# Mixture-of-experts loop: fp32 up weights on row halves, down by token halves, half as many turns

**Trace summary.** One profiled execution on the slowest core, in us unless ns is written; L12 is line 12 of the kernel. 1 busy time (PEld: TensorE's weight loads), 2 busy tenths in 40 slices (PEclk: granted clock), 3 DMA queues, 4 the chain that ended last, 5 costly groups with the idle time before them and its releaser, 6 DMA issues.

```text
span 904.4 us, 16583 instructions
## 1 busy us (share of the span) xinstructions
PE 801.3 (89%) x4403; PEld 540.5 (60%) x4403; DVE 595.0 (66%) x1392; ACT 535.6 (59%) x999; POOL 558.6 (62%) x574
## 2 busy tenths in 40 slices
PE   6959698884399999999999999999999999999624
PEld 3723267564266666666666666666666668888523
DVE  5966587898565666666666656566666666665546
ACT  5825344434166666666666666666666666666376
POOL 3420017777777777777777777777777774444551
PEclk9959898897599999999999999999999999999955
DMA  8740024343345554444545454544544467777196
GB/s 199 134 80 0 0 75 148 105 138 131 126 129 168 146 154 145 141 151 134 155 131 161 127 164 130 156 147 138 150 135 157 128 203 235 227 237 225 42 351 206
DMA packets 75202, 133.64 MB, mean 148 GB/s; under 512 B 15989, under 2 KB 48942, under 8 KB 75152
## 3 DMA queue, kind: packets, MB, share of 16 engines
q1 hardware_dynamic: 55952, 111.83, 40.8%
q0 software_dynamic: 19200, 21.28, 8.5%
HBM read 99.67 MB, written 29.71 MB: 143 GB/s over the span
## 4 chain that ended last, share of the span: by engine, by line
PE 79%; DVE 10%; ACT 5%; issue 3%; DMA 1%; POOL 1%; DVEq 0%; ACTq 0%; SPq 0%; POOLq 0%
PE bank L1364 40%; PE bank L1378 21%; PE bank L1266 4%; ACT y_and_rows L740 3%; PE bank L1343 3%; PE bank L1390 3%; PE bank L1280 2%; PE bank L1285 1%; PE bank L1206 1%; PE bank L1211 1%; DVE stats L986 1%; ACT quant_tmp L647 1%; PE bank L1222 1%; PE bank L1320 1%; DVE y_and_rows L842 0%
## 5 line engine op out<-in xcount | busy, mean ns | idle before, releaser
L549 POOL DMA_INDIRECT expert_rows<-y_and_rows,slot_all x256 | 250.2, 977 | 153.9 <-DVE slot_all L1019 76.1
L1137 DVE TENSOR_TENSOR conv_all<-conv_all,bank 128x512 f32<-128x512 f32 x340 | 227.2, 684 | 168.2 <-ACT conv_all L707 151.1
L707 ACT ACTIVATE conv_all<-bank 128x512 f32<-128x512 f32 (+1 forms) x408 | 243.8, 598 | 145.7 <-PE bank L1364 141.8
L1364 PE MATMUL bank<-xT_hi_lo,w 128*128 128x512 f32 (+1 forms) x748 | 293.0, 392 | 1.9 <-issue 1.9
L1364 PE MATMUL bank<-xT_lo_hi,w 128*128 128x512 f32 (+1 forms) x748 | 279.8, 374 | 0.0
L1364 PEld LDWEIGHTS bank<-xT_hi_lo,w 128*128 128x128 f32 x748 | 141.1, 189 | 74.2 <-issue 52.0
L1378 PE MATMUL bank<-conv_all,w 128*64 128x512 f32 (+1 forms) x680 | 178.4, 565 | 0.0
L559 POOL DMA_INDIRECT result_rows<-result_rows,dest_all x128 | 126.7, 990 | 58.4 <-issue 37.9
L1364 PEld LDWEIGHTS bank<-xT_lo_hi,w 128*128 128x128 f32 x748 | 141.4, 189 | 22.0
L559 POOL DMA_INDIRECT result_rows<-conv_all,dest_all x80 | 79.1, 989 | 37.2 <-issue 22.3
L1378 PEld LDWEIGHTS bank<-conv_all,w 128*64 128x64 f32 x680 | 51.5, 136 | 78.9 <-issue 75.3
(11 more groups left out here) (259 smaller groups left out, 1057.2 us busy)
## 6 DMA issues: line engine op xcount, KB each, us to landing
w<-expert_w SPq DMA_DIRECT2D x68, 704.0 KB
w<-expert_w SPq DMA_DIRECT2D x68, 192.0 KB
conv_all<-expert_rows SPq DMA_DIRECT2D x56, 132.0 KB
expert_w<-w_stacked SPq DMA_DIRECT2D x8, 704.0 KB
w_split<-expert_w SPq DMA_DIRECT2D x6, 704.0 KB
w_stacked<-expert_w SPq DMA_DIRECT2D x6, 704.0 KB
x_all<-in_x SPq DMA_DIRECT2D x16, 256.0 KB, 4.1
x_all<-y_and_rows POOLq DMA_DIRECT2D x16, 256.0 KB, 4.3
```

The costliest lines, as they stand in the source:

```text
L549: nc.gpsimd.indirect_dma_start(xs, bass.IndirectOffsetOnAxis(ap=slot_all[:, s, k * GH + g:k * GH + g + 1], axis=0), rows_all[:, s, g, :], ...
L707: nc.scalar.activation(sbuf[k % 3][0:m, :], h1_ps[k % 3][0:m, :], ACT.Silu).then_inc(silu_rdy, 1)
L1137: V.tensor_tensor(hbuf[k][0:m, :], sbuf[k % 3][0:m, :], h3, ALU.mult).then_inc(mul_rdy, 1)
L1364: ins = mm(ps[k % 3][:, rows_], wbuf[i][u][:, 128 * c:128 * c + 128], xT[p][u][:, rows_], start=p == 0, stop=p == 1)
```

**Starting point.**

- time, median of 3 runs: 909.76 us
- profiled execution, its own time: 906.14 us
- its span: 904.4 us
- mean granted TensorE clock: 0.932
- TensorE matmul busy: 801.3 us (89%)
- VectorE busy: 595.0 us (66%)
- GpSimd busy: 558.6 us (62%)
- ScalarE busy: 535.6 us (59%)

**Reference program.**

```python
x = x + conv_block(layernorm_over_channels(x))        # two masked, quantised 3x3 convolutions
t = to_tokens(x)                                      # 16384 x 64
flat = layernorm(t)
probs = softmax(flat @ router_w.T)
topk_probs, topk_idx = top_k(probs, 2)                # then normalised to gates
h1 = einsum('nc,ehc->neh', flat, w1)
h3 = einsum('nc,ehc->neh', flat, w3)
h = silu(h1) * h3                                     # hidden size 682
y = einsum('neh,ech->nec', h, w2)
out = t + einsum('ne,nec->nc', gates, y)              # the two chosen experts only
```

**Change tried.** The up weights stay plain fp32. w1 blocks lie on partitions 0 to 63 and w3 blocks on partitions 64 to 127, so that each up matmul contracts over 64 partitions, and the rows are copied to both halves of `xT`. The tail of w1 and w3 is done by token halves, each on one row half. Down runs by token halves that write the two column halves, where before even and odd hidden blocks wrote them and were added afterwards. Rows and results are turned in pairs, two turns each in place of four, and the two groups of turns lie together after up. VectorE no longer splits weights or rows. `ROWS_PER_TILE` goes from 3.8 to 4.5.

```diff
-    ROWS_AHEAD, ROWS_PER_TILE = 100, 3.8
+    ROWS_AHEAD, ROWS_PER_TILE = 100, 4.5
...
-    WST = (2 * HT + 1) * 128
+    WST = KT * 128
...
-        wr = sb("w13_rows", [128, 2, HT, C])
-        wt = sb("w13_tail", [128, C])
+        wr = sb("w13_rows", [128, HT, 2, C])
+        wt = sb("w13_tail", [128, 2, C])
...
-        wsp = sb("w13_split", [128, 2 * HT + 1, 2, C], F32R)
-        wstk = sb("w13_stacked", [128, WST], F32R)
...
-        wbuf = [[sb(f"w13_{u}", [128, WST], F32R)[:, :] for u in range(2)]]
+        wbuf = [[sb(f"w13_{u}", [128, WST])[:, :] for u in range(2)]]
...
+        wbuf.append([sb("w13_second", [128, WST])[:, :], wstk[:, :]])
         w2buf.append([yb[:, u * KT * C:(u + 1) * KT * C].rearrange("p (k c) -> p k c", k=KT) for u in range(2)])
...
         dest_all = sb("dest_all", [128, NT, 4], I32)
-        xT = [[sb(f"xT_{p}_{u}", [128, T], F32R) for u in range(2)] for p in ("hi_lo", "lo_hi")]
+        xT = [sb(f"xT_{u}", [128, T]) for u in range(2)]
         yk = [[t[:, p * GP * C:(p + 1) * GP * C] for p in range(NP)] for t in (yb, cb)]
...
             def copy_xT(j, u):
                 act.wait_ge(xt_rdy, j + 1)
-                nc.scalar.activation(xT[0][u][:], turn_ps[:], ACT.Copy)
-                nc.scalar.activation(xT[1][u][0:C, :], turn_ps[C:2 * C, :], ACT.Copy)
-                nc.scalar.activation(xT[1][u][C:2 * C, :], turn_ps[0:C, :], ACT.Copy).then_inc(xt_sb, 1)
+                for h in range(2):
+                    for t in range(2):
+                        ins = nc.scalar.activation(xT[u][C * h:C * h + C, TH * t:TH * t + TH],
+                                                   turn_ps[C * t:C * t + C, 0:TH], ACT.Copy)
+                ins.then_inc(xt_sb, 1)
             def copy_y(j, u):
                 act.wait_ge(w2_rdy, KT // 2 * j + KT // 2 + 2)
-                act.wait_ge(ro_rdy, j + 1)
-                nc.scalar.activation(ysb[u], y_ps[:], ACT.Copy).then_inc(y_sb, 1)
+                act.wait_ge(xt_rdy, j + 1)
+                nc.scalar.activation(ysb[u], y_ps[:, 0:TH], ACT.Copy).then_inc(y_sb, 1)
             def tile(j, v, two, first=False, last=0):
...
-                    dve.wait_ge(w_in, 64 * p + 64)
-                    V.tensor_copy(wsp[:, 0:2 * HT, 0, :], wr_)
-                    V.tensor_copy(wsp[:, 2 * HT, 0, :], wt[:]).then_inc(ws_rdy, 1)
-
-                def low(n):
-                    def work():
-                        dve.wait_ge(ws_rdy, 2 * p + 1)
-                        a = slice(4 * n, min(4 * n + 4, 2 * HT))
-                        ins = V.tensor_tensor(wsp[:, a, 1, :], wr_[:, a], wsp[:, a, 0, :].bitcast(F32), ALU.subtract)
-                        if 4 * n + 4 >= 2 * HT:
-                            V.tensor_tensor(wsp[:, 2 * HT, 1, :], wt[:], wsp[:, 2 * HT, 0, :].bitcast(F32), ALU.subtract
-                                            ).then_inc(ws_rdy, 1)
-                    return work
                 def norm_rows(u):
...
                 n = 4 >> two
                 for i in range(1 + two):
                     at = bass.ds(2 * j - 2 * NF + i if two else j, 1)
                     ins = V.tensor_scalar(second[u][:, n * i:n * i + n], xrow[u][:, n * i:n * i + n, C + 1],
                                           expert_of[:, two, at], float(TOK), ALU.not_equal, ALU.mult)
                 c(ins)
-                V.tensor_tensor(dest_all[:, bass.ds(j, 1), :].rearrange("p a g -> p (a g)"), second[u][:],
-                                xrow[u][:, :, C], ALU.add)
-                c(V.tensor_copy(hl[u][:, :, 0, :].bitcast(F32R), xr))
-                V.tensor_tensor(hl[u][:, :, 1, :], xr, hl[u][:, :, 0, :], ALU.subtract).then_inc(split_rdy, 1)
+                V.tensor_tensor(dest_all[:, j, :], second[u][:], xrow[u][:, :, C], ALU.add)
+                if j >= 2:
+                    dve.wait_ge(xt_rdy, j - 1)
+                V.tensor_copy(pairs_x[u].rearrange("p q (t c) -> p q t c", t=2),
+                              xrow[u][:, :, 0:C].rearrange("p (t q) c -> p q t c", t=2)).then_inc(split_rdy, 1)
...
-
-            def rows_out(j, v, r):
-
-                dve.wait_ge(ro_rdy, j + 3)
-                if not isinstance(j, int) or j >= RING:
+                    dve.wait_ge(xt_rdy, j + 3)
+                if j >= RING:
                     dve.wait_ge(y_out[v], 16 * (j - v - RING + 4))
-                V.tensor_reduce(yrow[r], turn_ps[:].rearrange("p (g h c) -> p g c h", g=4, h=2), AX.X,
-                                ALU.add).then_inc(yr_sb, 1)
+                V.tensor_copy(yrow[r].rearrange("p (t q) c -> p q t c", t=2),
+                              turn_ps[:, TH:T].rearrange("p (q t c) -> p q t c", q=2, t=2)).then_inc(yr_sb, 1)
...
-                        pe.wait_ge(wt_sb, 4 * p + 1)
-                    for t in range(4 * b, min(4 * b + 4, 2 * HT + 1)):
-                        ins = nc.tensor.transpose(w_bank(b)[:, 128 * (t % 4):128 * (t % 4) + 128],
-                                                  wsp[:, t, :, :].bitcast(F32).rearrange("p d c -> p (d c)"), ident[:])
-                    ins.then_inc(wt_ps, 1)
+                pe.wait_ge(w_in, 96 * p + 96)
+                if not isinstance(p, int) or p:
+                    pe.wait_ge(wt_sb, 3 * p)
+                for t in range(KT):
+                    to = w_bank(t // 4)[:, 128 * (t % 4):128 * (t % 4) + 128]
+                    rows_ = wr[:, t] if t < HT else wt[:]
+                    ins = nc.tensor.transpose(to, rows_.rearrange("p k c -> p (k c)"), ident[:])
+                    if t % 4 == 3 or t == HT:
+                        ins.then_inc(wt_ps, 1)
                 pe.wait_ge(w2_in, 16 * p + 16)
-                wait_apart(pe, wt_sb, 4 * p + 2)
...
-            def turn(j, u, first=False):
+            def turn(j, u):
                 pe.wait_ge(split_rdy, j + 3)
-                if not first:
-                    pe.wait_ge(yr_sb, j + 1)
-                for g in range(4):
-                    ins = nc.tensor.transpose(turn_ps[:, 128 * g:128 * g + 128],
-                                              hl[u][:, g, :, :].rearrange("p d c -> p (d c)"), ident[:])
-                ins.then_inc(xt_rdy, 1)
+                for q in range(2):
+                    ins = nc.tensor.transpose(turn_ps[:, 128 * q:128 * q + 128], pairs_x[u][:, q, :], ident[:])
+                return ins
+
+            def rows_out(j, u):
+
+                pe.wait_ge(y_sb, j + 2)
+                pe.wait_ge(yr_sb, j + 2)
+                for q in range(2):
+                    ins = nc.tensor.transpose(turn_ps[:, TH + 128 * q:TH + 128 * q + 128],
+                                              ysb[u][:, 128 * q:128 * q + 128], ident[:])
+                return ins
             def up(j, u, k, two=0):
...
                         pe.wait_ge(wt_in[1][u], (j - NF - u) * 16 + 32)
                     pe.wait_ge(xt_sb, j + 1)
                 pe.wait_ge(mul_rdy, n + 1)
-                if k < HT:
-                    parts = ((h1_ps, k, h1_rdy), (h3_ps, HT + k, h3_rdy))
-                else:
-                    parts = ((h1_ps, 2 * HT, h1_rdy),)
-                for ps, c, rdy in parts:
-                    for i in range(1 + two):
-                        rows_ = slice(TH * i, TH * i + (T >> two))
-                        for p in range(2):
-                            ins = mm(ps[k % 3][:, rows_], wbuf[i][u][:, 128 * c:128 * c + 128], xT[p][u][:, rows_],
-                                     start=p == 0, stop=p == 1)
-                    ins.then_inc(rdy, 1)
+                cols = slice(128 * k, 128 * k + 128)
+                for i in range(1 + two if k < HT else 1):
+                    for h, ps, rdy in ((0, h1_ps, h1_rdy), (1, h3_ps, h3_rdy)):
+                        half = slice(C * h, C * h + C)
+                        rows_ = slice(TH * i, TH * i + (T >> two)) if k < HT else slice(TH * h, TH * h + TH)
+                        w = wbuf[i if k < HT else h if two else 0][u]
+                        ins = mm(ps[k % 3][:, rows_], w[half, cols], xT[u][half, rows_], start=True, stop=True)
+                        if i == two or k == HT:
+                            ins.then_inc(rdy, 1)
             def down(j, u, k, two=0):
...
                 if k == 0:
                     pe.wait_ge(y_sb, j + 1)
                 wait_apart(pe, mul_rdy, KT * j + k + 5)
-                for e in range(1 + two):
-                    rows_ = slice(TH * e, TH * e + (T >> two))
-                    for i in range(k, k + 2):
-                        h = 64 * (i % 2)
-                        ins = mm(y_ps[h:h + 64, rows_], w2buf[e][u][:, i, :], hbuf[i][:, rows_],
-                                 start=i < 2 and e == 0, stop=i >= KT - 2 and e == two)
+                for i in range(k, k + 2):
+                    for e in range(2):
+                        ins = mm(y_ps[C * e:C * e + C, 0:TH], w2buf[e * two][u][:, i, :],
+                                 hbuf[i][:, TH * e:TH * e + TH], start=i == 0, stop=i == KT - 1)
```

(124 more changed lines are left out.)

31 lines of the change are left out of this document (9 added, 22 removed).

**Outcome.** The kernel now needs 4.4% less time.

| | before | after |
|---|---|---|
| time, median | 907.75 us (4 runs) | 867.66 us (4 runs, 866.77 to 872.37) |
| ratio after / before, 95% interval | | 0.9564 [0.9536, 0.9592] |
| span of the profiled execution | 904.4 us | 865.4 us |
| mean granted TensorE clock | 0.932 | 0.917 |

The account below looks back on a forecast made before the run. TensorE and GpSimd were taken to share the tile loop's bound; with TensorE done near 800 us, GpSimd's scatters would set the end at 808 to 811 us, an unchanged tail following: 909.8 - 48 gives 862 us, range 855 to 877.

Parts of the forecast that it names:

- Up on row halves: Up matmuls in TensorE's tile loop: at most 5.0 us a tile if the row halves overlap, from about 5.25.
- the strongest way to a slower kernel: Up in the tile loop: row halves don't overlap, a tile takes about 13 us, the kernel about 1,170 us; slower 0.09.
- Four turns of eight gone: TensorE's turns of rows and results in each tile: removing four of eight saves 0.4 us a tile.
- Down unchanged: Down matmuls in the tile loop: 12 records in 2.72 us a tile, which should not change.
- The loop starts about 10 us earlier: Start of the tile loop: VectorE no longer splits weights, so perhaps 10 us earlier; TensorE done near 800 us.
- GpSimd's 528 scatters set the end: GpSimd's row and result scatters: 528 at 1.289 us need 681 us, from 130 us to 811 us, or 808 us.
- GpSimd's floor: Earliest end of all GpSimd scatters, issued without a wait: 811 us, or 808 us at 1.275 us per row scatter.
- The end before at 857.6 us: End of the kernel before: result loads taken to start at 857.6 us, so the floor removes 47 to 50 us.
- Waits on rows cost nothing while GpSimd has a backlog: TensorE waiting for rows in the tile loop: claimed to add no time while GpSimd still has scatters to issue.
- The ring of 16 result buffers: Result buffers between TensorE and GpSimd: 16 should just hold TensorE's lead of about 15 tiles.
- The tail stays as it is: Work behind the last scatter, from the result loads on: claimed unchanged.

**Why the prediction was right on the time and wrong on what sets it.**

The forecast was 862 us with a range of 855 to 877, and 867.66 us came out. The main cause of the gain is TensorE's shorter tile: it is busy without a pause through the loop, before (260 to 840 us) and after (260 to 800 us), and a full tile fell from 8.88 to 8.25 us, a tile of two halves from 8.97 to 8.28 us. Over 56 and 12 tiles that is 56 x 0.63 + 12 x 0.69 = 44 us. The loop became 41.8 us shorter and the spans differ by 39.0 us. What else it needed is the faster interleaving of the row scatters (4.5 between the results of two tiles in place of 3.8): with the old rate put back the kernel took 888.7 us, so half of the gain was lost.

- **Up on row halves, at most 5.0 us a tile if the halves overlap: right.** It took 4.92 us where it had taken 5.27. With both products put on the same half it took 9.65 us and the kernel 1196 us, so the strongest way to a slower kernel that was named, halves that don't overlap, at about 1,170 us, was priced to 3%. No run changed up alone; that it saved 0.35 us a tile is read from the two traces.
- **Four turns of eight gone, 0.4 us a tile less: right in kind, a little large.** Four turns cost 0.59 us where eight cost 0.89, so 0.30 us. With each turn issued twice the tile grew by 0.44 us and the kernel to 899.6 us; with half of the turns left out of the kernel before, the tile fell by 0.44 us to 8.44. One turn so costs 0.11 us. The other 0.13 us went to the new place of the turns: there, eight cost 1.02 us; why is open.
- **Down unchanged: right,** 2.72 us before and 2.74 after.
- **The loop starts about 10 us earlier, so that TensorE is done near 800 us: wrong.** It started 0.8 us later, and TensorE was done at 810 us. VectorE no longer split weights, but TensorE had less work too, waited about 1.0 and 1.5 us for each 2,048 tokens of the routing stage, and its granted clock over 160 to 200 us was 0.83 in place of 0.96, with windows of 5 us at 0.50 and 0.70 that had 1.00 before. Of six groups of 16 row turns, for which VectorE waits, five took 3.4 to 3.8 us, where before five of six took 2.05. Filled with extra turns, the waits went away, the clock was 1.00 from 120 to 160 us and 0.96 from 160 to 200, and the loop started 5.9 us earlier. From the first row scatter to the first up matmul it took 107.3 us then, 115.4 without the filling and 113.7 in the kernel before, so the relief of VectorE was real, but was given back on TensorE. What that is worth in time stays open: the medians were 864.65 and 867.66 us with overlapping ranges.
- **GpSimd's 528 scatters set the end, at 808 to 811 us: wrong, and this is the step that failed.** The rate was right (1.284 us each where 1.289 was forecast), the conclusion wasn't. The forecast let GpSimd run from its first scatter to its last without a wait. It waited for TensorE three times, 11.4 us in all: 6.8 us for the results of the first tile, which had come in time before, and 2.5 and 3.0 us (with their usual gaps of 0.3) for those of tiles 65 and 66. So the last scatter ended at 819.6 us; without these waits it would have been about 808. With the waits of TensorE in routing filled, to take away 68 of the scatters as well, 88 us of GpSimd's time, left the kernel at 865.05 us, against 864.65 with all of them. A forecast by GpSimd's floor came within 6 us of the time by luck, as both engines end close together: without the late waits alone GpSimd would have ended 4.9 us earlier. This is an estimate from the trace, and by it a TensorE that is faster by more than about 5 us would indeed be held up by the scatters.
- **The end before at 857.6 us: a slip of 1 us.** The forecast set the end of the last scatter, 808 to 811 us, against 857.6 us, which is where the last scatter started before (it ended at 858.6, and the first result load began at 860.2). Read alike, its sum would have given about 861 us.
- **Waits on rows cost nothing while GpSimd has a backlog: wrong as a rule.** With the row scatters back at 3.8 a tile, and nothing else undone, GpSimd was idle only once up to about 776 us (5.3 us ahead of the first results), yet TensorE waited 12.8 us at once for rows, its clock fell, and the kernel took 888.7 us. The total of GpSimd's work was the same; its order made the loop 15.2 us longer and, with a start that was 3.7 us later in the profiled execution, the kernel 21 us. The change had set 4.5, and in the new kernel the rows came in time.
- **The ring of 16 result buffers holds TensorE's lead of about 15 tiles: right.** TensorE never paused for it. When the last row scatter began, at 643.8 us, GpSimd had issued the results of 35 tiles and TensorE was about 13 tiles further.
- **The tail stays as it is: right,** 46.8 us from the start of the last scatter to the end of the span, before and after. A small loss came ahead of it: the results of the last tile but one now reach GpSimd later within a tile, and the last scatter starts 9.0 us behind TensorE's last down in place of 7.0.

**What to carry to other kernels.**

When a second engine works without a pause close behind the first, look at more than its total: where it waits for the first one, at the start too, when it ends, and whether the part that the first engine waits for comes in time. A faster loop needs its feeder's order set anew. To take work from an engine that is waited for pays only if the next one in the chain stays at full clock; look at the granted clock in windows of a few us before counting the relief.

**What the runs showed of the hardware that was not expected.**

- Extra fp32 turns, in waits of 1.0 and 1.5 us, took the granted clock from 0.83 over 160 to 200 us (a run that had the waits) to 0.96, and the stage became shorter with more work in it.
- Two row halves in fp32 gave 1.96 times the pace of one (4.92 against 9.65 us for the same 24 records). The Trainium skill ("TensorE: Matmul & The Clock Gate", Part 3, "Measured speedup vs the span model") reports 3.07 times for four row groups; no run here has four.
- The indirect scatters of GpSimd took 0.97 to 1.00 us and a gap of 0.30 us each in all kernels, at a DMA share of 0.4 (the new kernel, 1.284 us in all) and little more at 0.5 (half of the turns left out of the old one, 1.295 us).
